# Window attention: float32 scores on four array quadrants, with two score banks and one value bank

### What is the reference?

```python
qk = jnp.einsum('bchw,oc->bohw', x, qk_w)
v = jax.nn.relu(jnp.einsum('bchw,oc->bohw', x, v_w))
...
attn = jax.nn.softmax(jnp.einsum('bhnd,bhmd->bhnm', q, k) * SCALE, axis=-1)
o = jnp.einsum('bhnm,bhmd->bhnd', attn, vv)
...
out = o_remote + o_close
...
x = x + _L0_conv_ref(_gn(x), L0_conv_qk_w, L0_conv_v_w)
```

### What does the change do?

The query tile keeps its layout, but each window's scores become two 64x64 matmuls, one per head, on the head's own rows of the array. In windows of odd number the two heads' outputs are crossed (head 0 to partitions 64 to 127), so four neighbouring matmuls use all four quadrants. Even and odd windows go to different banks; the second bank is taken from the values. The values' high and low parts and VectorE's readers follow the crossed layout, and VectorE's subtraction becomes two instructions. A dummy weight load stands ahead of the scores.

```diff
-        ps_s = pb("ps_s", [P, 512])
+        ps_s = pb("ps_s", [P, 2, 512])
...
-        ps_v = [pb(f"ps_v{i}", [P, 512]) for i in range(2)]
+        ps_v = pb("ps_v", [P, 512])
...
+        def by_parity(a):
+            return a[:, :, 0:GROUP // 2].rearrange("p o (w t) -> p o w t", t=TOK)
...
+            def settle():
+
+                nc.tensor.ldweights(w_hi[:, 0, 0:P], tile_position=(0, 0))
...
-                for w in range(NW):
-                    f = mm(ps_s[:, w * TOK:w * TOK + TOK], q_f[:, g % 2, w, :], tokens(k_f[:, hp, :], dil, r, w),
-                           start=True, stop=True)
+                settle()
+                for j in range(NW // 2):
+                    for odd in range(2):
+                        w = 2 * j + odd
+                        for h in range(2):
+                            o, half = slice(64 * h, 64 * h + 64), 64 * (h ^ odd)
+                            f = mm(ps_s[half:half + 64, odd, j * TOK:j * TOK + TOK], q_f[o, g % 2, w, 64 * h:64 * h + 64],
+                                   tokens(k_f[o, hp, :], dil, r, w), start=True, stop=True)
                 f.then_inc(s_scores, 1)
...
             def values(at, g):
                 m, dil, r, hp = place(g)
-                pe.wait_ge(s_vlo, at.step(g - 2))
+                pe.wait_ge(s_vlo, at.step(g - 1))
...
-                        f = three(ps_v[g % 2][:, w * DH:w * DH + P], [a[:, dil, c, at_w] for a in (xn_hi, xn_lo)],
+                        f = three(ps_v[:, w * DH:w * DH + P], [a[:, dil, c, at_w] for a in (xn_hi, xn_lo)],
...
-                        src = ps_v[g % 2][64 * odd:64 * odd + 64, :].rearrange("p (j n) -> p j n", n=P)
-                        f = nc.scalar.activation(v_hi[64 * h:64 * h + 64, g % 2, odd::2, DH * h:DH * h + DH],
+                        half = 64 * (h ^ odd)
+                        src = ps_v[64 * odd:64 * odd + 64, :].rearrange("p (j n) -> p j n", n=P)
+                        f = nc.scalar.activation(v_hi[half:half + 64, g % 2, odd::2, DH * h:DH * h + DH],
...
-                V.tensor_reduce(smax[:, g % 2, :], by_window(ps_s[:, 0:GROUP]), axis=AX, op=ALU.max).then_inc(s_max, 1)
+                V.tensor_reduce(smax[:, g % 2, :].rearrange("p (j o) -> p o j", o=2), by_parity(ps_s), axis=AX, op=ALU.max).then_inc(s_max, 1)
...
-                V.tensor_tensor(by_window(shifted[:, g % 2, :]), by_window(ps_s[:, 0:GROUP]),
-                                smax[:, g % 2, :].unsqueeze(2).to_broadcast([P, NW, TOK]),
-                                ALU.subtract).then_inc(s_shift, 1)
+                for odd in range(2):
+                    f = V.tensor_tensor(by_window(shifted[:, g % 2, :])[:, odd::2, :], by_window(ps_s[:, odd, 0:GROUP // 2]),
+                                        smax[:, g % 2, odd::2].unsqueeze(2).to_broadcast([P, NW // 2, TOK]), ALU.subtract)
+                f.then_inc(s_shift, 1)
...
-                        src = ps_v[g % 2][64 * odd:64 * odd + 64, :].rearrange("p (j n) -> p j n", n=P)
-                        at_h = (slice(64 * h, 64 * h + 64), g % 2, slice(odd, NW, 2), slice(DH * h, DH * h + DH))
+                        half = 64 * (h ^ odd)
+                        src = ps_v[64 * odd:64 * odd + 64, :].rearrange("p (j n) -> p j n", n=P)
+                        at_h = (slice(half, half + 64), g % 2, slice(odd, NW, 2), slice(DH * h, DH * h + DH))
```

### What does the profiler show before the change?

The page is one execution under the profiler, slowest core; times in us unless marked ns, Lnnn a source line. Parts: engine busy times, 40 slices in busy tenths (PEclk is TensorE's granted clock), DMA queues, the critical chain, the costliest instruction groups (busy, mean ns, idle before and its releaser), DMA issues.

```text
span 6242.4 us, 222348 instructions
## 1 busy us (share of the span) xinstructions
PE 6125.2 (98%) x91594; PEld 5388.3 (86%) x91594; DVE 4969.5 (80%) x10995; ACT 5765.3 (92%) x11831; POOL 3654.6 (59%) x4206
## 2 busy tenths in 40 slices
PE   6999999999999999999999999999999999999999
PEld 5888888888888888888888888888888888888888
DVE  7888777887778877788877788777887778877787
ACT  6999999999999999999999999999999999999998
POOL 5655556655566555665555655556655566555565
PEclk9999999999999999999999999999999999999999
DMA  1101111001110011110111101111001111011110
GB/s 48 44 3 43 43 44 43 11 36 43 44 43 30 16 43 44 43 44 2 43 44 43 44 3 42 44 43 44 24 22 44 43 44 44 3 43 43 44 43 23
DMA packets 20684, 225.17 MB, mean 36 GB/s; under 512 B 2272, under 2 KB 2656, under 8 KB 2912
## 3 DMA queue, kind: packets, MB, share of 16 engines
q1 hardware_dynamic: 18720, 208.74, 8.4%
q10 hardware_dynamic: 832, 0.86, 0.0%
HBM read 106.84 MB, written 102.76 MB: 34 GB/s over the span
## 4 chain that ended last, share of the span: by engine, by line
PE 97%; issue 1%; ACT 1%; DMA 0%; DVE 0%; POOL 0%; ACTq 0%; POOLq 0%; DVEq 0%
PE ps_s L363 29%; PE ps_v L318 7%; PE ps_v L320 7%; PE ps_v L319 7%; PE ps_t L372 6%; PE ps_q L318 6%; PE ps_q L319 6%; PE ps_q L320 6%; PE ps_o L318 5%; PE ps_o L319 5%; PE ps_o L320 5%; PE ps_k L318 3%; PE ps_k L319 3%; PE ps_k L320 3%; DMA group_mean<-grp_dram 0%
## 5 line engine op out<-in xcount | busy, mean ns | idle before, releaser
L584 DVE SCALAR_TENSOR_TENSOR v_lo<-ps_v,v_hi 64x256 f16<-64x256 f32 x4108 | 1730.5, 421 | 497.6 <-ACT v_hi L480 453.6
L363 PE MATMUL ps_s<-k_f,q_f 128*128 128x49 f32 x16384 | 1996.3, 283 | 0.0
L363 PEld LDWEIGHTS ps_s<-k_f,q_f 128*128 128x128 f32 x16384 | 1910.1, 192 | 0.0
L480 ACT ACTIVATE v_hi<-ps_v 64x256 f16<-64x256 f32 x4108 | 1553.6, 378 | 154.3 <-PE ps_o L320 95.6
L695 POOL TENSOR_TENSOR xn_lo<-xt,xn_hi 128x392 f16<-128x392 f32 x1047 | 933.4, 913 | 1077.4 <-ACT xn_hi L434 1075.1
L711 POOL TENSOR_TENSOR p_lo<-probs,p_hi 64x392 f16<-64x392 f32 x1027 | 929.2, 905 | 1035.8 <-ACT p_hi L434 1022.9
L320 PE MATMUL ps_v<-w_hi,xn_lo 128*128 128x128 f16 x8216 | 1429.5, 219 | 4.8 <-issue 4.6
L319 PE MATMUL ps_v<-w_lo,xn_hi 128*128 128x128 f16 x8216 | 1428.6, 219 | 0.0
L318 PE MATMUL ps_v<-w_hi,xn_hi 128*128 128x128 f16 x8216 | 1427.7, 219 | 0.0
L434 ACT ACTIVATE q_f<-ps_q 64x392 f32<-64x392 f32 x2052 | 1018.2, 496 | 165.1 <-PE ps_q L320 143.9
L434 ACT ACTIVATE p_hi<-probs 64x392 f16<-64x392 f32 x2054 | 1094.2, 533 | 12.1
(11 more groups left out here) (67 smaller groups left out, 11494.5 us busy)
## 6 DMA issues: line engine op xcount, KB each, us to landing
img<-x_dram SPq DMA_DIRECT2D x66, 1568.0 KB, 8.9
out_dram<-img SPq DMA_DIRECT2D x64, 1568.0 KB, 6.1
w_f<-qk_wt_dram ACTq DMA_DIRECT2D x1, 512.0 KB, 11.8
w_f<-v_wt_dram ACTq DMA_DIRECT2D x1, 256.0 KB, 19.5
group_mean<-grp_dram ACTq DMA_DIRECT2D x1, 64.0 KB, 19.0
select<-sel_dram ACTq DMA_DIRECT2D x1, 12.2 KB, 15.1
```

The source lines that it names most:

```text
L363: f = mm(ps_s[:, w * TOK:w * TOK + TOK], q_f[:, g % 2, w, :], tokens(k_f[:, hp, :], dil, r, w), start=True, stop=True)
L480: f = nc.scalar.activation(v_hi[64 * h:64 * h + 64, g % 2, odd::2, DH * h:DH * h + DH], src[:, :, DH * h:DH * h + DH], ACT.Relu)
L584: f = V.scalar_tensor_tensor(v_lo[at_h], src[:, :, DH * h:DH * h + DH], 0.0, v_hi[at_h], ALU.max, ALU.subtract)
```

### How fast was the old version?

| | before |
|---|---|
| time, median of 2 runs | 6239.57 us (6239.07 to 6240.07) |
| profiled execution: time, span | 6244.16 us, 6242.4 us |
| TensorE busy, matmul / weight load | 6125.2 us (98%) / 5388.3 us (86%) |
| ScalarE (ACT) busy | 5765.3 us (92%) |
| VectorE (DVE) busy | 4969.5 us (80%) |
| GpSimd (POOL) busy | 3654.6 us (59%) |
| chain that ended last: PE, of it the scores | 97%, 29% |
| granted TensorE clock, mean | 0.998 |

### What did the forecast say?

The prediction took a ring through TensorE, ScalarE and VectorE as the bound: 7.28 us plus 0.9 for scores, 8.2 us a step, about 8,380 us over 1024 steps, 8,400 with start and end; range 7,900 to 9,200.

### Faster or slower?

Change in run time: +57.9%.

The changed kernel took 9853.03 us (median of 2 runs, 9841.90 to 9864.16) against 6239.57 us before: ratio 1.579, 95% interval 1.571 to 1.587. The profiled execution took 9864.16 us, with a span of 9862.3 us. The forecast of 8,400 us had the direction right and the size too small; the range ended at 9,200.

What follows compares the result with a forecast made beforehand.

Steps and rivals of the forecast that it cites:

- The ring: Across TensorE, ScalarE and VectorE: with one value bank, once-overlapped links run in series, mean 7.28 us a step plus scores.
- TensorE's saving: In the score matmuls: about 0.9 us a step saved by quadrant matmuls, more than given back by waiting for v_lo.
- the extra weight load: Ahead of the scores on TensorE: claimed small beside the score saving, no size given.
- the mix of dilated windows: Mix and turn, before v_hi: claimed to run within the wait (0.18 us) and cost nothing.
- The scores: TensorE's score matmuls: 1.77 us falls to about 0.9; full overlap would give about 0.45, none leaves 1.77.
- The clock: TensorE's links: no clock term; values 1.34 and query projection 1.02 us kept their durations from the kernel before.
- The forecast's own sum: Whole kernel: 7.28 us plus scores per step; scores at 0.45 give about 7,920 us, at 1.77 about 9,270.
- The way it could have ended not slower: Values released early enough that TensorE's saving counts until ScalarE binds, about 5,850 us; faster 0.03, within 2% 0.03.

### Why was the prediction too low?

**Main cause.** The change made the kernel slower because it gives one of the two value banks to the scores. That alone, done in the kernel before, took 11,349 us against 6,242. With two value banks again and the rest of the change kept, the kernel took 5,808 us (it leaves out the high part of the turned probabilities to free the bank; the instructions are as many and as large). With one bank, the next step's value matmuls wait until VectorE has read the bank for `v_lo`; `v_lo` waits for ScalarE's `v_hi`; ScalarE reaches `v_hi` only after copying a query projection that TensorE issues after these value matmuls and the scores. The order of the three engines' programs makes that one ring around each step, 8.40 us long in a plain step with keys at the upper clock, where a step before took about 6.1 us (6,240 / 1024).

**The ring: right.** The forecast drew this ring and put it at 7.28 us a step plus the scores, and said that TensorE's saving would be more than given back. The trace has every link at the forecast duration (`v_hi` 1.55, `v_lo` 1.73, `q_f` 1.01 us), and TensorE idle before the values for 3.1 us in each step. With TensorE's pause filled with matmuls that nothing reads, so that the clock stays up, the step is 8.42 us (8,621.6 / 1024) and the kernel 8,623 us, near the forecast 8,400. That it is so near is partly luck: the scores were put too high, which offsets small terms that were left out. These are the gap of about 0.1 us at the extra weight load, 0.06 us from `v_lo` to the values, and the mix of dilated windows: the forecast let the mix cost nothing, but `v_hi` waits 0.54 us for it there, against 0.18 in a plain step.

**The scores: right in kind, a little dear.** The forecast took 0.9 us for the scores, an estimate between 0.45 and 1.77. At the upper clock they take 0.61 us for neighbouring windows and 0.86 to 0.90 for dilated ones, 0.74 on average, against 1.77 before. The Trainium skill, "TensorEngine Tiling (Array Packing)", section "Tiling Modes", says that the 64x64 tiles can load weights and multiply independently of each other; the trace agrees, with twice as many matmuls, each on a quarter of the array, in about a third to a half of the time. In the scores that start at 5009.81 us of the trace after, the first four start within 0.02 us of each other.

**The clock: the step that failed.** The forecast says nothing of the clock. All of TensorE's terms (values 1.34, query projection 1.02, scores) were carried over at the duration that they had in a kernel in which TensorE never paused, granted clock 0.998. After the change it pauses about 3.1 us for `v_lo` in each step, and in about three quarters of the steps it runs part or all of the values at 1.2 GHz, and often the scores and the query projection too. In one such step the values take 2.67 us in place of 1.44 and the scores 0.90 in place of 0.62, both on the ring. A value matmul lasts 0.27 us on average in the changed kernel and 0.22 with the pause filled, on the same instructions. Filling the pause took the time from 9,853 to 8,623 us, so the lower clock costs 1,230 us. The forecast's own sum shows the same gap elsewhere: with the scores at 1.77 us it gives 9,270, and the kernel before with one value bank, whose scores are those, took 11,349 at a granted clock of 0.811. The Trainium skill, "TensorE: Matmul & The Clock Gate", section "HAM oscillation — how this bites in real kernels", describes such a swing: bursts of matmuls separated by waits begin at the half clock each time. The trace agrees in part: the half clock goes when the pauses are filled (granted clock 0.997), but after most pauses the values begin at the full clock and fall to half partway (625 of 1,027 groups), and 260 groups run at the full clock throughout.

**The way it could have ended not slower** was a looser ring, with ScalarE binding at about 5,850 us. The ring is not loose. But with two value banks the rest of the change does reach that limit: 5,808 us, ScalarE 96% busy.

The sum, from measured times: 6,242 before; 434 less for the quadrant scores with the value banks kept (5,808, in the kernel that leaves out the high part); 2,816 more for the ring at the upper clock (8,623); 1,230 more for the lower clock (9,853).

### What carries over to other kernels?

A buffer's second copy is worth what it lets overlap, not what its reader takes: before giving one up, write the ring that one copy closes, through every engine's program order, and sum its links. If that ring leaves TensorE a pause in each round, price TensorE's links at the lower clock as well, since matmuls on the ring after a pause may run at half speed. A local gain (1.77 to 0.61 us for the scores) can be real and still lose to the ring that pays for it: on the ring the quadrant scores are worth 1,496 us (9,853 against 11,349 with one bank alone), and the ring costs 5,106.

### What did the runs show of the hardware?

- Adding 2.7 us of unused matmuls to each step made the kernel 1,230 us faster, with the granted clock going from 0.838 to 0.997.
- The length of the pause alone does not decide what follows: of two neighbouring pauses of 3.07 and 3.06 us, the values after one ran about 0.056 us apart, after the other 0.107 from the second matmul on.
- The place where the clock falls moves in order from step to step. In four steps in a row, each 10.3 us long, it fell about 18, 17, 16 and 15 matmuls into the values (4957.64 to 4988.53 us); in four of 9.9 us about 5, 11, 16 and 22 matmuls in (5026.68 to 5056.41 us). What sets the place was not tried.
- The same 64x64 float32 scores take 0.61 us when the keys of a window are neighbouring pixels and 0.86 to 0.90 us when they are dilated, both at the upper clock. Why was not tried.
